# Graph network with a mixture of experts: routing in four groups inside the update stage, the expert output bias in the copy from PSUM, layer-norm roots between the gathers

## What was changed

Routing is done in four groups (tiles 0 to 2, 3 to 5, 6 and 7, 8 and 9), whose router and rank steps stand at given tiles of the update loop, with the running counts carried in SBUF from group to group. GpSimd scatters tiles between the roots of the update loop: it waits for the zeros in `slots` and for the first group's places after the roots of tile 5. The output bias of each expert is loaded with its weights (one DMA more for each chunk, 128 x 512) and added in the copy of the output from PSUM; the products of the gate weights with the bias table, their transposes and their adds are gone. The weights of a chunk are loaded once the last output of that buffer is copied. The two roots and shifts of the next layer norm stand between the gathers, two tiles behind them. The diff, without declarations of tiles and semaphores:

```diff
--- before.py
+++ after.py
@@ -48,7 +48,7 @@
 SLOT_ROWS = (EXPERTS + 1) * EXPERT_ROWS
 CHUNKS_MAX = EXPERTS + (2 * NODES - EXPERTS) // CHUNK
 W1_COLS = KT * FF + 2
-FIRST_ROUTED = 7
+GROUPS = [(range(0, 3), 5, 6), (range(3, 6), 8, 9), (range(6, 8), 10, 11), (range(8, 10), 12, 12)]
 
 
 VEC = {}
@@ -71,15 +71,11 @@
     for t in range(TILES + 2):
         if t < TILES:
             jobs.append(("update", t))
-        if t == TILES - 1:
-            jobs.append(("router", 0))
-        if t == TILES:
-            jobs.append(("rank",))
+        jobs += [("router", g) for g, (_, at, _) in enumerate(GROUPS) if at == t]
+        jobs += [("rank", g) for g, (_, _, at) in enumerate(GROUPS) if at == t]
         if t >= 2:
             jobs.append(("h1_T", t - 2))
-    jobs.append(("router", 1))
-    jobs += [("gate_T", q) for q in range(3)]
-    jobs += [("moe_bias", t) for t in range(TILES)]
+    jobs += [("router", len(GROUPS) - 1), ("rank", len(GROUPS) - 1)]
     jobs += [("gin", r, c, f) for r in range(2) for c in range(NC3) for f in range(2)]
     jobs += [("up", h, c) for h in range(8) for c in range(NC3)]
     jobs += [("down", o, c) for o in range(KT) for c in range(NC3)]
...
@@ -522,11 +517,10 @@
             sp.dma_start(slots.rearrange("(p r) (h d) -> p (r h) d", p=P, h=2), zeros[:, :].bitcast(F32).unsqueeze(1)
                          .broadcast_to([P, 2 * SLOT_ROWS // P, D // 2])).then_inc(cleared, 16)
             sp.wait_ge(gelu_in, TILES)
-            sp.dma_start(moe_b2, a["moe_b2"]).then_inc(landed["moe_b2"], 16)
-
-            def load_weights(s, chunk):
-                e = chunk.weights()
+
+            def load_weights(s, e):
                 sp.dma_start(moe_w1[s], a["moe_w1"][bass.ds(e, 1), :, :].rearrange("e p n -> p (e n)")).then_inc(moe_in[s], 16)
+                sp.dma_start(moe_b2[s], a["moe_b2"][bass.ds(e, 1), :].broadcast_to([P, D])).then_inc(moe_in[s], 16)
                 sp.dma_start(moe_w2[s], a["moe_w2"][bass.ds(e, 1), :, :, :].rearrange("e p k f -> p (e k) f")).then_inc(moe_in[s], 16)
 
             def load_tokens(s, chunk):
@@ -537,29 +531,28 @@
             ahead, done = Chunk(sp, "ahead"), Chunk(sp, "done")
             for s in range(2):
                 sp.sem_inc(moe_stored[s], 16)
-            load_weights(0, ahead)
+            load_weights(0, ahead.weights())
             sp.wait_ge(scattered, 16 * 2 * TILES)
             load_tokens(0, ahead)
             ahead.advance()
             load_tokens(1, ahead)
-            load_weights(1, ahead)
+            load_weights(1, ahead.weights())
             ahead.advance()
             with sp.Fori(0, n_rounds) as i:
                 for s in range(2):
+                    expert = ahead.weights()
                     sp.wait_ge(tok_T[s], i * KT + KT)
                     load_tokens(s, ahead)
-                    sp.wait_ge(moe_full[s], i * 3 + (2 + s))
-                    load_weights(s, ahead)
+                    sp.wait_ge(moe_copied[s], i * 3 + (3 + s))
+                    load_weights(s, expert)
                     ahead.advance()
-                    for b in range(2):
-                        sp.wait_ge(moe_copied[b], i * 3 + (3 - b + s * (1 + b)))
                     sp.dma_start(slots[bass.ds(done.rows(), CHUNK), :].rearrange("(p r) d -> p r d", p=P), moe_o[s])\
                       .then_inc(moe_stored[s], 16)
                     done.advance()
             for s in range(2):
                 sp.wait_ge(moe_stored[s], n_rounds * 16 + 16)
                 sp.wait_ge(tok_in[s], n_rounds * 16 + 16)
-                sp.wait_ge(moe_in[s], n_rounds * 32 + 32)
+                sp.wait_ge(moe_in[s], n_rounds * 48 + 48)
             sp.wait_ge(moe_drained, 1)
             sp.sem_inc(moe_landed, 1)
             sp.wait_ge(h2_ready, TILES)
...
@@ -641,28 +636,44 @@
                     to, ex = in_place(s)
                     pl.tensor_copy(to, ex).then_inc(converted["pool"], 1)
 
+            def scatter(t):
+
+                for k in range(2):
+                    pl.indirect_dma_start(slots[:, :], bass.IndirectOffsetOnAxis(ap=place_of[k][:, t:t + 1], axis=0),
+                                          H[:, t, :], None).then_inc(scattered, 16)
+
+            waiting = []
             for t in range(TILES):
                 inv_std("update", t)
+                if waiting:
+                    scatter(waiting.pop(0))
                 inv_std("x1", t)
-
-            pl.iota(chunk_steps, pattern=[[CHUNK, 4]], base=0, channel_multiplier=0,
-                    allow_small_or_imprecise_dtypes=True).then_inc(consts, 1)
-            pl.wait_ge(cleared, 16)
-            for g, ts in enumerate((range(FIRST_ROUTED), range(FIRST_ROUTED, TILES))):
-                pl.wait_ge(placed, g + 1)
-                for t in ts:
-                    for k in range(2):
-                        pl.indirect_dma_start(slots[:, :], bass.IndirectOffsetOnAxis(ap=place_of[k][:, t:t + 1], axis=0),
-                                              H[:, t, :], None).then_inc(scattered, 16)
+                for g, (ts, _, at) in enumerate(GROUPS):
+                    if at == t + 1:
+                        if g == 0:
+                            pl.wait_ge(cleared, 16)
+                        pl.wait_ge(placed, g + 1)
+                        waiting += ts
+                if waiting:
+                    scatter(waiting.pop(0))
+            for t in waiting:
+                scatter(t)
+            for g, (ts, _, at) in enumerate(GROUPS):
+                if at > TILES:
+                    pl.wait_ge(placed, g + 1)
+                    for t in ts:
+                        scatter(t)
             full(pl, ("update", TILES - 1))
             pl.wait_ge(pool, 6)
             pl.tensor_scalar(eyeps, ident[0:TP, 0:TP], eps1, None, ALU.mult).then_inc(pool, 1)
             pl.wait_ge(moe_landed, 1)
             for t in range(TILES):
+                if t >= 2:
+                    scale_and_shift("x2", t - 2)
                 for k in range(2):
                     pl.indirect_dma_start(back[t][k], None, slots[:, :],
                                           bass.IndirectOffsetOnAxis(ap=place_of[k][:, t:t + 1], axis=0)).then_inc(gathered[t], 16)
-            for t in range(TILES):
+            for t in range(TILES - 2, TILES):
                 scale_and_shift("x2", t)
             for t in range(TILES):
                 pl.wait_ge(h2_ready, t + 1)
@@ -761,11 +772,6 @@
                                                ACT.Copy), job)
             ac.wait_ge(logits_in, 1)
             nc.scalar.activation(top_v, top_v, ACT.Exp).then_inc(exp_done, 1)
-            for q in range(3):
-                w = min(4, TILES - 4 * q) * TP
-                job = ("gate_T", q)
-                full(ac, job)
-                frees(nc.scalar.activation(gateT[:, q * 500:q * 500 + w], bank(job)[0:EXPERTS, 0:w], ACT.Copy), job)
             n_rounds = chunk_rounds(ac)
             for s in range(2):
                 ac.sem_inc(hid_ready[s], 1)
@@ -1052,13 +1058,16 @@
             def place(g, ts):
 
                 these = slice(ts[0], ts[-1] + 1)
-                if g == 0:
-                    ve.wait_ge(rank_full, 1)
-                else:
-                    full(ve, ("rank",))
-                ranks = bank(("rank",))[0:TP, ts[0] * EXPERTS:(ts[-1] + 1) * EXPERTS].rearrange("p (t e) -> p t e", t=len(ts))
+                job = ("rank", g)
+                full(ve, job)
+                n = len(ts)
+                ranks = bank(job)[0:TP, 0:n * EXPERTS].rearrange("p (t e) -> p t e", t=n)
+                if g > 0:
+                    ve.wait_ge(carried, g)
+                chain(nc.vector.tensor_tensor(rank_all[:, 0:n, :], ranks, carry.unsqueeze(1).broadcast_to([TP, n, EXPERTS]), ALU.add))
+                nc.vector.tensor_tensor(carry, carry, bank(job)[0:TP, n * EXPERTS:(n + 1) * EXPERTS], ALU.add).then_inc(carried, 1)
                 for k in range(2):
-                    did(nc.vector.tensor_tensor(ranked[k][:, these, :], pick[k][:, these, :], ranks, ALU.mult))
+                    did(nc.vector.tensor_tensor(ranked[k][:, these, :], pick[k][:, these, :], rank_all[:, 0:n, :], ALU.mult))
                 settle()
                 for k in range(2):
                     did(nc.vector.tensor_reduce(rank_of[k][:, these], ranked[k][:, these, :], AX, ALU.add))
@@ -1070,8 +1079,10 @@
                         did(ins)
                     else:
                         ins.then_inc(placed, 1)
-
-            groups = (range(FIRST_ROUTED), range(FIRST_ROUTED, TILES))
+                ve.wait_ge(carried, g + 1)
+                ve.sem_inc(bank_free[Q(job) % BANKS], 1)
+
+            chain(nc.vector.memset(carry, 0.0))
             ve.wait_ge(rows_in, 48)
             ve.wait_ge(x_in, 32 * TILES)
             for t in range(TILES + 2):
@@ -1096,21 +1107,22 @@
                     chain(nc.vector.tensor_tensor(g, g, rows[:, 2, :], ALU.add))
```

(116 more changed lines are left out.)

## The program it belongs to

```python
x = x + L0_gnn(layernorm(x), edge_attr, ...)   # the graph update; it ends in a layer norm
x = x + L0_ffn(layernorm(x), ...)              # mixture of experts
x = x + L1_gnn(layernorm(x), ...)
x = x + L1_ffn(layernorm(x), ...)

def L0_ffn(x_flat, router_w, w1_all, b1_all, w2_all, b2_all):    # 8 experts, the best 2 per node
    router_probs = softmax(x_flat @ router_w.T)
    expert_weights, expert_indices = top_k(router_probs, 2)
    expert_weights = expert_weights / (sum(expert_weights) + 1e-09)
    h = relu(einsum('lc,efc->lef', x_flat, w1_all) + b1_all)
    out_all = einsum('lef,ecf->lec', h, w2_all) + b2_all
    out_sel = take_along_axis(out_all, expert_indices)
    return sum(out_sel * expert_weights)
```

## The kernel as it stood

| what | before |
|---|---|
| time, median of 3 runs | 998.4 us (995.78 to 1001.49) |
| time of the profiled execution | 994.13 us |
| its span | 992.4 us |
| busy: TensorE, VectorE, ScalarE, GpSimd | 751.3, 527.1, 177.3, 182.7 us |
| mean granted TensorE clock | 0.881 |
| chain that ended last | PE 51%, DMA 21%, DVE 13%, POOL 7% |
| update stage, first drain to last statistics | 400 to 484 us |
| scatters, first to last | 484 to 513.5 us |
| chunks of the experts | 524 to 621 us |
| gathers, first to last | 628 to 659.5 us |

### One profiled run, no edit

The page is one execution under the profiler, slowest core; times in us unless marked ns, Lnnn a source line. Parts: engine busy times, 40 slices in busy tenths (PEclk is TensorE's granted clock), DMA queues, the critical chain, the costliest instruction groups (busy, mean ns, idle before and its releaser), DMA issues.

```text
span 992.4 us, 14727 instructions
## 1 busy us (share of the span) xinstructions
PE 751.3 (76%) x5047; PEld 475.5 (48%) x5047; DVE 527.1 (53%) x1448; ACT 177.3 (18%) x337; POOL 182.7 (18%) x207
## 2 busy tenths in 40 slices
PE   1566676677689949499578999039999999889873
PEld 1444454455447843245435555027855455555431
DVE  7696787877870252799532333328123202250986
ACT  3121120010041100011100000014133302243112
POOL 4000000000010000122460000565100000020696
PEclk9997888887999989799558999659999999979787
DMA  4899989999930003999375666543060000220002
GB/s 172 298 372 387 319 310 335 347 347 334 348 143 1 1 2 144 358 349 348 100 200 204 236 225 212 161 120 135 37 254 1 0 1 0 87 87 0 1 0 104
DMA packets 60141, 175.65 MB, mean 177 GB/s; under 512 B 9186, under 2 KB 36834, under 8 KB 48824
## 3 DMA queue, kind: packets, MB, share of 16 engines
q1 hardware_dynamic: 51128, 164.68, 45.8%
q0 software_dynamic: 8960, 10.29, 3.9%
HBM read 132.63 MB, written 42.28 MB: 176 GB/s over the span
## 4 chain that ended last, share of the span: by engine, by line
PE 51%; DMA 21%; DVE 13%; POOL 7%; issue 3%; SPq 3%; ACT 1%; POOLq 0%; DVEq 0%; ACTq 0%
PE psum L1277 20%; DMA X<-in_edge_attr 12%; PE psum L1367 7%; DMA spare<-in_edge_attr 6%; PE psum L1297 5%; PE psum L1496 4%; PE psum L1507 4%; DVE late L1225 4%; PE psum L1552 4%; POOL slots L655 2%; PE psum L1302 2%; DVE ln_st L865 2%; SPq L478 1%; POOL U L663 1%; PE psum L1486 1%
## 5 line engine op out<-in xcount | busy, mean ns | idle before, releaser
L1297 PE MATMUL psum<-X 128*32 128x128 f32 x1728 | 74.8, 327 | 61.5 <-DMA X<-in_edge_attr 52.5
L627 POOL TENSOR_TENSOR ln_rs<-ln_ve,small 125x1 f32<-125x1 f32 x60 | 43.3, 722 | 298.8 <-DVE ln_ve L869 297.0
L1297 PEld LDWEIGHTS psum<-X 128*32 128x32 f32 x1728 | 55.8, 130 | 74.6 <-DMA X<-in_edge_attr 41.4
L1367 PE MATMUL psum<-AT,hi 125*128 125x500 f32 (+1 forms) x240 | 55.0, 366 | 43.0 <-ACT hi L717 43.0
L934 DVE TENSOR_SCALAR spare<-U,X 128x200 bf16<-128x200 f32 x328 | 83.6, 319 | 0.0
L1277 PE MATMUL psum<-HT,W 128*128 128x417 f32 (+1 forms) x192 | 67.3, 512 | 0.0
L1367 PEld LDWEIGHTS psum<-AT,hi 125*128 125x128 f32 x240 | 41.0, 196 | 51.6 <-ACT hi L717 45.3
L709 ACT ACTIVATE X<-psum 128x128 f32<-128x128 f32 x81 | 22.5, 278 | 241.1 <-PE psum L1297 219.3
L1277 PE MATMUL psum<-HT,late 128*128 128x417 f32 (+1 forms) x144 | 57.3, 554 | 3.2 <-DVE late L1225 2.3
L929 DVE TENSOR_TENSOR spare<-U 128x500 bf16<-128x500 f32 x82 | 55.7, 679 | 0.3 <-issue 0.3
L1367 PE MATMUL psum<-AT,lo 125*128 125x500 f32 (+1 forms) x240 | 54.5, 364 | 0.2 <-DVE lo L997 0.2
(11 more groups left out here) (237 smaller groups left out, 1211.1 us busy)
## 6 DMA issues: line engine op xcount, KB each, us to landing
X<-in_edge_attr SPq DMA_DIRECT2D x54, 1024.0 KB, 7.3
spare<-in_edge_attr SPq DMA_DIRECT2D x27, 1024.0 KB, 7.1
slots<-zeros SPq DMA_DIRECT2D x1, 27648.0 KB, 89.1
spare<-slots SPq DMA_DIRECT2D x10, 768.0 KB, 6.6
slots<-U SPq DMA_DIRECT2D x8, 768.0 KB, 5.4
W<-in_moe_w SPq DMA_DIRECT2D x10, 512.0 KB, 4.8
W<-in_w SPq DMA_DIRECT2D x2, 2048.0 KB, 10.7
late<-in_tv_w SPq DMA_DIRECT2D x1, 4096.0 KB, 14.0
```

The costliest lines, as they stand in the source:

```text
L627: pl.tensor_tensor(o, v, minus_half[0:v.shape[0], :], ALU.pow).then_inc(inv_std_ready, 1)
L1297: mm = nc.tensor.matmul(psum[s][HOT * f:HOT * (f + 1), 0:P], dst_hot[s][:, j, :], edge_rows[s][:, j * D + f * P:j * D + (f + 1) * P], star ...
L1367: mm = nc.tensor.matmul(b[:, 0:w], part[0:TP, n % (2 * GROUP), f * P:(f + 1) * P], AT3[:, s, c:c + w], start=opens, stop=False, skip_group ...
```

## Forecast, written ahead of the run

Where the change acts, the prediction took chains, not one engine's load, to bound the kernel. Its sum was 998.4 + 16 (last scatter's landing) + 9 (gathers) = 1023 us, 8 in 10 between 1008 and 1034.

## Measured

New time over old: 1.0229, so slower.

| | before | after |
|---|---|---|
| time, median | 997.09 us (993.74 to 1001.49, 4 runs) | 1017.85 us (1015.48 to 1021.47, 4 runs) |
| ratio, 95% interval | | 1.0229 [1.0178, 1.0279] |
| profiled execution: time, span | 994.13, 992.4 us | 1015.48, 1013.6 us |
| busy: TensorE, VectorE, ScalarE, GpSimd | 751.3, 527.1, 177.3, 182.7 us | 736.6, 523.1, 175.8, 182.9 us |

A forecast was written before the change was run, and what follows sets the result against it.

The forecast's parts named there:

- the larger of its two terms: Update stage to last scatter's landing: GpSimd's wait for the zeros holds back a root VectorE needs; 16 us lost.
- the two terms: 16 us lost up to the last scatter's landing, and 9 us lost at the gathers.
- The zeros land 89.1 us after their issue: Update stage: the transfer of zeros into the slots, issued at 389.6 us, lands at 478.7; no scatter may start before.
- The root of the next update comes after the zeros and two scatters: Update loop, after the sixth tile: GpSimd's root moves from 449.8 to about 482.5 us; VectorE stands some 32 us.
- Catching up costs 25 us for the tiles: VectorE after the zeros: 25 us tiles, 7 routing, scatters and colder TensorE, 9 last group's router, ranks, places; until 523.5.
- Four scatters stand behind the last places: End of update stage: four last scatters take 6 us and 6 to land, at 535.5 instead of 519.5; 16 us lost.
- Roots between the gathers make two tiles cost 12 us: Gathers: landing 4.6, VectorE 2.9, roots 1.5, issues 3.0 us per two tiles; last issue 684.9, statistics about 692; 9 lost.
- The chunks are bound by TensorE and the bias in the copy is hidden: Chunk rounds: TensorE sets the pace at 11.6 us a chunk; adding the bias in the output copy costs nothing.
- Taking the bias products away gains nothing: Between update stage and chunks: the bias products ran on TensorE under the scatters, so removing them gains nothing.

## Looking back

### Why the prediction was right

The prediction said 1023 us (1008 to 1034), 25 us slower; measured were 1017.85 us, slower by 20.8, with an interval of 18 to 28 us. Its mechanism for the larger of its two terms was right, and it is the main cause: in the new order GpSimd waits for the transfer of zeros in the middle of the update loop, with the roots that VectorE needs behind that wait. It sat idle for 26.9 us. With half as many zeros, so that they land before GpSimd asks for them, and the rest of the change in place, the kernel took 991.37 us, 0.9975 of the time before; the same half in the kernel before changed nothing (0.9992). With only the scatters put back behind the update loop it took 1006.81 us, and the way from the zeros to the last landing fell from 146.6 to 133.5 us. That the sum of the two terms came so near is luck in part: one was 5 us too large, and about 6 us of losses were not in it.

Point by point, counted from the issue of the zeros where the prediction gave a time of the trace:

- *The zeros land 89.1 us after their issue, whatever the order of the engines.* They took 89.2. In the trace of before, from 440 to 472 us, that transfer ran at 348 to 350 GB/s, and with half the bytes it landed after 48.6 to 48.9 us. The Trainium skill, "DMA: Bandwidth & Descriptors", section "Where 436 GB/s comes from", puts the limit between HBM and SBUF at about 358 GB/s for a core. The zeros, written from SBUF to DRAM, agree with it within 3%; the edge stage of the same trace doesn't, it moved 393 GB/s from 60 to 85 us while it read edge features, and the measurement decides.
- *The root of the next update comes after the zeros and two scatters, 92.9 us after their issue.* It came at 92.5. That is 32 us later than before the change (60.2), as the prediction had it, but VectorE stood idle for 26.5 us of that and not for all 32.
- *Catching up costs 25 us for the tiles, 7 for routing, scatters in between and a colder TensorE, and 9 for the last group: last places at 133.9.* They were ready at 133.3; only this total was read from the trace, not each of its terms. The update of tile 9 ran partly at the lower clock (8 of its matmuls in 6.20 us, the other 8 in 3.60).
- *Four scatters stand behind the last places, 6 us, and 6 more to land: 145.9, 16 us lost.* Four did, and the last landed at 146.6: 16.7 us lost. But those four did not wait for the places, as the prediction's path has it. GpSimd had ten scatters to issue after its last root (124.0) and issued them back to back; the places were ready 0.4 us before the seventh of them, the first that needed them, went out. By these rows earlier places alone would have won nothing, and that the time came out as forecast, since both paths end together, is luck. The last landing took 8.4 us, not 6.0; it took 7.9 to 10.0 in all other runs as well, in the kernel before with half the zeros too, so this is not shown to be the change's doing.
- *Roots between the gathers make two tiles cost 12 us, 9 us lost.* The mechanism was right, its size more than twice too large: two tiles cost 10.9 to 11.5 us, and 58.7 us passed from the first gather to the last variance, where the prediction had 64 and the kernel before took 54.7. So 4.0 us were lost; with the roots alone put behind the gathers again it was 55.1. The terms that were too large are the landing (4.2 us from the end of the second issue, not 4.6), the roots with their shift (1.1 us up to the next issue, not 1.5) and the first pair: four pairs of 12 us from the end of tile 1 at 634.3 give 682.3 for the last issue, and the prediction has 684.9, 2.6 us more without a term for it.
- *The chunks are bound by TensorE and the bias in the copy is hidden.* This holds for the copies (0.69 us, as before) and the rounds (11.6 us a chunk), and fails at both ends, where nothing hides. The way from the last copy to the first gather grew from 6.8 to 9.9 us. The weights of a chunk, now three transfers and issued only behind the last copy, stand ahead of the last store. With the store ahead of them it was 8.8, and then the last, useless load of weights ended it; so that order is shown for 1.1 of the 3.1 us. The first chunk's first product took 7.76 us instead of 5.42, at the lower clock. This was the term left out of the sum, 5.8 us (2.7 in the chunks, 3.1 at their end); with 4 in place of 9 for the gathers the errors nearly cancel, and that is luck.
- *Taking the bias products away gains nothing.* Their 17.4 us on TensorE ran while it would have waited for the scatters, and with the scatters, the roots and the store put back, so that only the groups and the bias were changed, the kernel took 1.003 [0.9985, 1.0074] of the time before. Without them its wait ahead of the first chunk is longer; before and after:

```profile
500.61 17.40 PE L1277 MATMUL psum<-U,W 8*125 8x512 f32 x20 [0.71 <-ACT W L768]
524.17 2.79 PE L1486 MATMUL psum<-ident,spare 128*128 128x128 f32 x12 [6.17 <-DMA spare<-slots]
```

```profile
533.58 2.79 PE L1478 MATMUL psum<-ident,spare 128*128 128x128 f32 x12 [19.47 <-DMA spare<-slots]
```

The expected gain, most of 30 us of scatters moved into the update loop, was there to be had only in part. With half the zeros the last scatter was issued 113.5 us after them instead of 123.9: 10 us won, though 20 scatters take 30. Half of them still stood behind the last root, since the places of a group are worked out three or four steps of the loop after its last tile and only one tile's scatters go between two roots. The ten that went ahead are worth 15 us, and the last root came 5.9 us later than before (99.2 in place of 93.4 us after the issue of the zeros), which took back the rest. These 10 us paid for the losses at the gathers and at the end of the chunks, and the kernel came out even.

What stays open: whether the longer idle time without the bias products causes the lower clock of the first chunk. The two kernels with the bias products waited 6.2 and 8.3 us ahead of it, and the first product took 5.42 us in both. Of the six kernels without them five waited 19.5 to 34.7 us, and it took 7.6 to 8.2; but the sixth, the one with half the zeros, waited 19.7 us, the clock rose before the first product, and it took 5.42 again. No run put the bias products back alone. Open as well is what the load of the bias itself costs at the end of the chunks, since no run took it away.

### What to carry to other kernels

Before work is moved forward on an engine, look up when what it must wait for really lands, and who stands behind that engine's next instruction: one wait of 27 us ahead of a root of 0.6 us stopped VectorE and TensorE as well. Work moved from behind a loop into it gains at most the part that no longer stands behind it, here half of 30 us, less what it makes the loop longer; count what the engine still has to issue after the loop before blaming the input that comes last. A short operation put between two issues costs a wait for a landing when its input comes from an issue just ahead of it. Taking away what lies under another engine's wait, as the bias products did, wins nothing by itself.

### What the runs showed of the hardware

- Two gathers of 125 rows of 2 KB, issued back to back, had landed 4.2 to 4.7 us after the second issue had ended, read where VectorE begins on them (631.3 to 636.0 us before the change, 658.0 to 662.2 after it). The Trainium skill, "DMA: Bandwidth & Descriptors", section "Anatomy of one DMA — SWDGE (gpsimd) path", gives 2.0 us and the bytes at 436 GB/s for one transfer, which makes an estimate of 2.6 us for 256,000 bytes; the measured landing of the second gather of a tile, counted from the start of its issue and with at least one other gather under way, is 5.2 to 6.2 us in the two traces (medians 5.7 and 5.6), twice that, and it decides.
- The granted TensorE clock of the first chunk differed between kernels with the same wait ahead of it. The windows of 4 us (their length, the busy times of PE, PEld (TensorE's weight loads), DVE, ACT and POOL, the granted clock, the share of the DMA engines and GB/s) show it after the change, and then with half the zeros. The first product of the first chunk started at 537.1 us in the one and at 523.1 in the other:

```profile
537.00:541.00 4.00, 3.89 (x6) 2.18 (x7) 0.00 (x0) 0.00 (x0) 0.00 (x0) 0.50 1.02 355
541.00:545.00 4.00, 4.00 (x14) 2.35 (x13) 0.00 (x0) 0.67 (x2) 0.00 (x0) 0.89 0.10 43
```

```profile
521.00:525.00 4.00, 3.26 (x13) 2.19 (x12) 1.69 (x4) 0.00 (x0) 0.00 (x0) 0.76 0.96 367
...
529.00:533.00 4.00, 4.00 (x16) 2.17 (x15) 2.51 (x5) 0.12 (x1) 0.00 (x0) 1.00 0.00 0
```

In all eight traces the clock stood at 0.50 through the wait ahead of the first chunk. A clock of 0.50 is the level of 1.2 GHz, 1.00 that of 2.4 GHz.
